# Two graph layers in one kernel: three of four turned tiles of x go through VectorE blocks and DRAM instead of TensorE

## The chip, the cores and the metric

The kernel runs on one Trainium2 chip, on all 8 cores. Each core takes 8 of the 64 graphs and the cores exchange nothing. The time is the device time of the slowest core, in microseconds (us). A core has five engines that run side by side: TensorE (PE, matrix products and transposes), VectorE (DVE), ScalarE (ACT), GpSimd (POOL) and SyncE (SP), which here only issues DMAs. They meet through semaphores alone, and each works through its own instructions in order.

## The reference

A graph has 128 nodes and 384 features, so x of a graph is one 128 x 384 tile. Two layers run one after the other, each with a residual and a layer norm:

```
layer 0:  q,k,v = x Wq, x Wk, x Wv + bv          12 heads of 32
          a = softmax(q k^T / sqrt(384) + adj)   masked where a whole row of logits is 0
          x1 = layernorm(x + (a v) Wo + bo)
layer 1:  the same attention with 8 heads of 48 and biases on q, k, v
          h  = alpha1 * rms(x1 + attention) + gamma1
          y  = alpha2 * rms(h + silu(h W1 + b1) W2 + b2) + gamma2     W1: 384 x 1536
          out = layernorm(x1 + y)
```

All of it is in float32. The kernel writes each float32 operand of a product as a rounded high part plus the rest (low part) and multiplies high by high, high by low and low by high, so a product costs three passes and each operand has to be split in two.

## The kernel before

The 8 graphs of a core form two groups of 4. Work goes in 16 steps n: step n attends graph n % 8 in layer n // 8. Four phases of 4 steps share the projections: phase ph projects K, Q and V for 4 graphs together. A projection needs x with the features on the partitions (xT, 384 x 512, as three chunks c of 128 x 512), while attention, residual and norm leave it with the nodes on the partitions (x_nat). So x is turned four times:

- Turn 1 at step 5, for phase 2 (graphs 0 to 3 of layer 1): `turn_x(2)`, read by ScalarE in `high` and by VectorE in `evacuate`, where kind is "X". Projection K of phase 2 is what waits for it.
- Turn 2 at step 9, for phase 3 (graphs 4 to 7): the same functions.
- Turn 3 at step 13 (TURN_STEP), h of the first group for W1: `turn_h(0, c)`, `high_h`, `low_h`. `first(0, 0)` waits for it.
- Turn 4 after `second(0, 2)`, h of the second group: `turn_h(1, c)`. `first(1, 0)` waits for it, one `second` later.

A turn is 12 TensorE transposes of 128x128 into three PSUM banks (three chunks, four graphs), then per chunk a ScalarE copy that rounds (high part) and a VectorE subtraction (low part). The consumer on TensorE waits per chunk: its matmuls on chunk 0 start when chunk 0 is split.

The order of each engine is written out by hand: tables EARLY, MIDDLE, BEFORE and AFTER say at which place of a step a projection or a turn stands, and the loops over n follow them. On TensorE a step is: scores of n+1 (`score`), turn, projections, `output(n-1)`, projections, `turn_probs(n)`, projections, `attend(n)`. `output(n)` waits for `low_o(n)` on VectorE, the last thing of VectorE's step; ScalarE's step ends with `high_o(n)` and then `high_w`, a split of a weight that was loaded (at step 4 the weight V1). VectorE's step begins with `add_adjacency(n+1)`. POOL's `finish(n)` writes the normed tile into x_nat and raises fin_ready. SyncE's loop issues the weight loads of LOAD_AT, each of which waits until the staging area is free, and stores of x1 for the last residual.

After the 16 steps comes the feed forward part: `first(t, m)` makes chunk m (12 of them) of the hidden layer for group t, ScalarE and VectorE apply silu and split (`silu`, `split_gate`, order GATE), `second(t, g)` multiplies by W2. Part of W2 (w24) lies in xT, behind h; `xT_free` tells that `second(0, 3)` has read it and turn 4 may overwrite it.

## Time and profile before

| | us |
|---|---|
| median of 3 runs | 274.33 |
| lowest and highest | 274.2, 274.83 |
| profiled execution, its own time | 274.4 |
| span of its slowest core (core 1), first to last instruction | 272.5 |
| outside the span | 1.9 |
| TensorE busy | 259.5 (95% of the span) |
| VectorE, ScalarE, GpSimd busy | 180.6, 158.7, 151.8 (66%, 58%, 56%) |
| DMA moved | 20.58 MB, mean 76 GB/s |

The page says for each engine how long its instructions ran, and follows the chain of work that ended last back from the last instruction. TensorE's granted clock was 0.991 of full speed on this core. All times in the text are us from the start of the span. A gap in front of an instruction is followed, in brackets, by what released it.

### The profile page before, as it was taken

The numbers are of one execution on the slowest core, as the hardware profiler recorded it, in microseconds if no ns is written. First come the engines' busy times: TensorE is split into PE (matmuls) and PEld (weight loads), VectorE is DVE, ScalarE is ACT, GpSimd is POOL, SyncE is SP. The second block draws the span as 40 slices with busy tenths as digits, with TensorE's granted clock in tenths as the row PEclk, the third lists the DMA queues.
The fourth block names the chain that finished last, engine by engine and source line by source line (L and its number), as shares of the span: only waits on it lengthen the run. The fifth ranks groups of instructions, "written<-read, shape, count | busy, mean of one in ns | idle before, by whom it ended". The sixth has DMA issues, their size and how long they took to land.

```text
span 272.5 us, 6095 instructions; the slowest of 8 cores (270.9 to 272.5 us)
## 1 busy us (share of the span) xinstructions
PE 259.5 (95%) x2080; PEld 228.7 (84%) x2080; DVE 180.6 (66%) x608; ACT 158.7 (58%) x480; POOL 151.8 (56%) x182
## 2 busy tenths in 40 slices
PE   1999999999999999999999999999999999999990
PEld 1789887899888799888899888788999988899980
DVE  2448977999997967737685664588564664326664
ACT  3447977998899678484855985698100267530000
POOL 1005655687767785678779779549931436003331
PEclk9999999999999999999999999999999999999996
DMA  6989654004513320600013003505011012000011
GB/s 126 245 222 267 118 143 149 2 1 120 147 8 111 125 49 32 188 17 4 2 34 116 29 1 89 124 23 169 5 58 60 11 47 61 0 0 2 30 49 37
DMA packets 17102, 20.58 MB, mean 76 GB/s; under 512 B 3376, under 2 KB 16304, under 8 KB 17072
## 3 DMA queue, kind: packets, MB, share of 16 engines
q1 hardware_dynamic: 17072, 20.20, 26.9%
q8 instruction: 17, 0.28, 0.4%
q14 instruction: 13, 0.11, 0.2%
HBM read 17.05 MB, written 3.15 MB: 74 GB/s over the span
## 4 chain that ended last, share of the span: by engine, by line
PE 95%; DMA 1%; DVE 1%; issue 1%; POOL 0%; ACT 0%; POOLq 0%; SPq 0%; DVEq 0%
PE bank L630 18%; PE bank L610 18%; PE bank L480 14%; PE bank L477 10%; PE bank L576 9%; PE bank L546 6%; PE bank L507 6%; PE bank L522 4%; PE bank L560 4%; DMA stage<-in_L_gnn_Wk_dram 1%; PE bank L566 1%; PE bank L533 1%; PE bank L493 1%; PE bank L587 1%; POOL z_scalars L1198 0%
## 5 line engine op out<-in xcount | busy, mean ns | idle before, releaser
L724 ACT ACTIVATE probs<-scores,neg_max 128x128 f32<-128x128 f32 x160 | 62.2, 395 | 11.8 <-DVE neg_max L917 10.2
L610 PE MATMUL bank<-xT,w_slot 128*128 128x512 f32 x216 | 51.2, 393 | 0.0
L1152 POOL TENSOR_TENSOR probs<-probs,weight 128x512 f32<-128x512 f32 x40 | 40.6, 1041 | 17.5 <-DVE weight L938 15.0
L610 PEld LDWEIGHTS bank<-xT,w_slot 128*128 128x128 f32 x216 | 40.1, 188 | 8.6 <-issue 0.4
L917 DVE CUSTOM_DVE_ANT_0 scores<-bank,adj 128x128 f32<-128x128 f32 x160 | 35.0, 286 | 0.4 <-PE bank L522 0.3
L724 ACT ACTIVATION_READ_ACCUMULATOR probs<-scores,neg_max 128x1 f32 x160 | 30.8, 193 | 0.0
L736 ACT ACTIVATE pT<-bank 128x512 f32<-128x512 f32 x40 | 21.1, 590 | 11.7 <-PE bank L546 11.7
L480 PE MATMUL bank<-xT,w_slot 128*128 128x512 f32 x108 | 27.0, 397 | 0.0
L975 DVE TENSOR_TENSOR gT<-bank,gT 128x512 fp32r<-128x512 f32 x24 | 16.2, 689 | 16.1 <-ACT gT L775 15.9
L1198 POOL TENSOR_TENSOR z_scalars<-z_scalars,minus_half 128x1 f32<-128x1 f32 x8 | 6.4, 798 | 33.5 <-DVE z_scalars L990 33.5
L480 PEld LDWEIGHTS bank<-xT,w_slot 128*128 128x128 f32 x108 | 19.7, 188 | 4.0
L477 PE MATMUL bank<-w_slot,xT 128*128 128x384 f32 x108 | 21.6, 345 | 0.0
L862 DVE SCALAR_TENSOR_TENSOR w_slot<-stage,w_slot 128x1152 fp32r<-128x1152 f32 (+1 forms) x16 | 18.3, 1146 | 3.8 <-ACT w_slot L689 3.8
L507 PE MATMUL bank<-xT,w_slot 128*128 128x512 f32 x54 | 15.3, 453 | 5.5 <-DVE w_slot L1016 5.5
L546 PE MATMUL bank<-ident,probs 128*128 128x128 f32 x160 | 20.2, 273 | 0.0
L630 PE MATMUL bank<-w_slot,gT 128*128 128x384 f32 x108 | 20.2, 335 | 0.0
L770 ACT ACTIVATE bank<-bank,b_c 128x512 f32<-128x512 f32 x19 | 12.5, 659 | 13.1 <-PE bank L610 13.1
L546 PEld LDWEIGHTS bank<-ident,probs 128*128 128x128 f32 x160 | 18.4, 141 | 1.3 <-issue 0.3
L630 PEld LDWEIGHTS bank<-w_slot,gT 128*128 128x128 f32 x108 | 18.9, 188 | 0.2
L477 PEld LDWEIGHTS bank<-w_slot,xT 128*128 128x128 f32 x108 | 18.4, 188 | 0.7
L507 PEld LDWEIGHTS bank<-xT,w_slot 128*128 128x128 f32 x54 | 12.1, 226 | 8.3 <-issue 5.4
L630 PE MATMUL bank<-w_o,gT 128*128 128x384 f32 x96 | 17.9, 334 | 0.0
(128 smaller groups left out, 520.2 us busy)
## 6 DMA issues: line engine op xcount, KB each, us to landing
stage<-in_L_gnn_w_dram SPq DMA_DIRECT2D x8, 576.0 KB, 4.5
x_nat<-in_x_dram SPq DMA_DIRECT2D x2, 768.0 KB, 15.2
x<-x_nat SPq DMA_DIRECT2D x8, 192.0 KB, 3.5
v<-x SPq DMA_DIRECT2D x8, 192.0 KB, 2.7
out_dram<-xb SPq DMA_DIRECT2D x7, 192.0 KB, 1.9
probs<-in_x_turned_dram SPq DMA_DIRECT2D x3, 256.0 KB, 6.6
pT<-in_x_turned_dram SPq DMA_DIRECT2D x1, 768.0 KB, 13.0
stage<-in_L_gnn_Wk_dram SPq DMA_DIRECT2D x3, 192.0 KB, 6.8
```

The source lines that it names most:

```text
L477: mm = pe.matmul(dst[:, 0:D], x_T[ph][:, a, c, i * P:(i + 1) * P], w[:, b, c, :], start=k == 0, stop=k == len(todo) - 1)
L480: mm = pe.matmul(dst, w[:, a, c, i * P:(i + 1) * P], x_T[ph][:, b, c, :], start=k == 0, stop=k == len(todo) - 1)
L507: mm = pe.matmul(bank[:, BANK_OF[kind, 0, i], :], w_slot[:, slot, a, c, i * P:(i + 1) * P], xT[:, b, c, :], start=c == 0 and k == 0, stop= ...
L546: mm = pe.transpose(s_bank[:, q, j * P:(j + 1) * P], probs[:, n % 2, q * HB + j, :], ident[:, :])
L576: mm = pe.matmul(o_bank[:, 0:D], oT[:, a, c, :], w_o[n // N][:, b, c, :], start=k == 0, stop=k == len(todo) - 1)
L610: mm = pe.matmul(f_banks[F_AT[k]], w[:, a, c, (m % PIECE) * P:(m % PIECE + 1) * P], xT[:, b, c, :], start=i == 0, stop=i == len(todo) - 1)
L630: mm = pe.matmul(s_bank[:, n % 3, 0:D], gT[:, m, a, g * P:(g + 1) * P], place[:, b, at, :], start=m == order[0] and i == 0, stop=m == orde ...
L724: op = act.activation(probs[:, n % 2, h, :], scores[:, h, :], ACT.Exp, scale=-1.0, bias=neg_max[:, n % 2, h:h + 1], accum_out=row_sum[:, n ...
L736: act.activation(pT[:, q * HB:(q + 1) * HB, :].rearrange("p h k -> p (h k)"), s_bank[:, q, :], ACT.Copy).then_inc(pT_ready, 1)
L862: dve.scalar_tensor_tensor(out=dst[:, LOW], in0=staged, scalar=scale, in1=dst[:, HIGH].bitcast(F32), op0=ALU.mult, op1=ALU.subtract).then_ ...
L917: op = dve.tensor_tensor_reduce(out=scores[:, h, :], in0=s_bank[:, j, c * P:(c + 1) * P], in1=adj[:, n % N, :], scale=-1.0, scalar=HIGHEST ...
L1152: pool.tensor_tensor(probs[:, n % 2, hs, :], probs[:, n % 2, hs, :], weight[:, n % 2, hs].unsqueeze(2).to_broadcast([P, HB, P]), ALU.mult) ...
```

## The change

Of the 16 tiles that the four turns take, 13 (list TURNED: the first three graphs of turns 1 to 3, all four of turn 4) are no longer transposed by TensorE. For each of them VectorE turns the 128x384 tile in blocks of 32x32 (`turn_blocks`, one instruction); SyncE writes the blocks to DRAM with four DMAs whose contiguous runs are 32 floats, 128 bytes (`store_blocks`), which puts them in their places of the turned tile; it waits for these, and reads the turned tile back (`load_turned`, rows of 128 floats), into the third staging area (early_x) or, for turn 4, into parts of scores and probs (late_x). TensorE transposes only the last graph of turns 1 to 3, into one bank. The splits read accordingly: for turns 1 to 3 one ScalarE copy and one VectorE subtraction of 128x1152 from the staging area (`high_early`, `low_early`), then one each of 128x384 from PSUM; K of the phase waits for all of it at once. Turn 4 keeps its three pairs of 128x512, now from SBUF. Since early_x takes the staging area of the weight w13, that load moves from step 10 to step 14.

```diff
-        EARLY[s0], BEFORE[s0], AFTER[s0] = [("X", ph, c) for c in range(DC)], [("K", ph, 0), ("K", ph, 1)], [("K", ph, 2)]
+        EARLY[s0], BEFORE[s0], AFTER[s0] = [("X", ph, 0)], [("K", ph, 0), ("K", ph, 1)], [("K", ph, 2)]
...
+TURNED = [n for n in range(0, STEPS) if n % G < G - 1 or n // G == PHASES - 1]
+BLOCK_NO = {n: i for i, n in enumerate(TURNED)}
...
+    x_again = nc.dram_tensor("x_again", [STEPS, D, P], F32, kind="Internal").ap()
...
+        early_x = stage[:, 2, :, :]
+        late_x = [scores[:, 0:4, :].rearrange("p h k -> p (h k)"), scores[:, 4:8, :].rearrange("p h k -> p (h k)"),
+                  probs[:, 0, 0:4, :].rearrange("p h k -> p (h k)")]
+        def blocks_at(n):
+            if n < N:
+                return squares[:, :]
...
+        def early_cols(a):
+            return xT[:, a, :, 0:(G - 1) * P]
+        def last_cols(a):
+            return xT[:, a, :, (G - 1) * P:TOK]
...
         LOAD_AT = {1: ["K1"], 2: ["Q1"], 3: ["V1"], 4: ["O1"], 6: ["w10"], 7: ["w11"], 9: ["w12"],
-                   10: ["w13"], 11: ["w20"], 12: ["w23"], 14: ["w21"], 15: ["w22"]}
+                   11: ["w20"], 12: ["w23"], 14: ["w21", "w13"], 15: ["w22"]}
...
+            def store_blocks(n):
+                sp.wait_ge(blocks_made, BLOCK_NO[n] + 1)
+                places = x_again[n].rearrange("(e b) (i a) -> i b e a", b=32, a=32)
+                for i in range(P // 32):
+                    sp.dma_start(places[i], blocks_at(n)[32 * i:32 * (i + 1), :].rearrange("b (e a) -> b e a", a=32)).then_inc(blocks_stored[n % G], 16)
+            def load_turned(n):
+                ph, cols = n // G, slice((n % G) * P, (n % G + 1) * P)
+                sp.wait_ge(blocks_stored[n % G], 64 * stores_of(n))
+                src = x_again[n].rearrange("(c p) k -> p c k", p=P)
+                if n < N + G:
+                    sp.dma_start(early_x[:, :, cols], src).then_inc(early_loaded[ph], 16)
+                else:
+                    for c in range(DC):
+                        sp.dma_start(late_x[c][:, cols], src[:, c, :]).then_inc(early_loaded[ph], 16)
...
+                if n - 2 in TURNED and n - 2 < N + G:
+                    move_x(n - 2)
                 for name in LOAD_AT.get(n, []):
...
             load_w("w25")
+            for n in range(N + G, STEPS):
+                store_blocks(n)
+            for n in range(N + G, STEPS):
+                load_turned(n)
...
             def turn_x(ph):
-                for last in (False, True):
-                    pe.wait_ge(fin_ready, G * (ph - 1) - (0 if last else 1))
-                    for c in range(DC):
-                        use = ("X", ph, c)
-                        if not last:
-                            wait_emptied(pe, EMPTIED_BEFORE[use])
-                        for g in range(G - 1, G) if last else range(G - 1):
-                            mm = pe.transpose(bank[:, BANK_OF[use], g * P:(g + 1) * P],
-                                              x_nat[:, (ph % GROUPS) * G + g, c * P:(c + 1) * P], ident[:, :])
-                        if last:
-                            mm.then_inc(j_ready, 1)
+                use = ("X", ph, 0)
+                wait_emptied(pe, EMPTIED_BEFORE[use])
+                pe.wait_ge(fin_ready, G * (ph - 1))
+                for c in range(DC):
+                    mm = pe.transpose(bank[:, BANK_OF[use], c * P:(c + 1) * P],
+                                      x_nat[:, (ph % GROUPS) * G + G - 1, c * P:(c + 1) * P], ident[:, :])
+                mm.then_inc(j_ready, 1)
...
-            for c in range(DC):
-                turn_h(1, c)
             second(0, 3)
...
                 if kind == "X":
+                    high_early(ph - GROUPS, ("V", 0 if ph == GROUPS else GROUPS, G - 1))
                     act.wait_ge(j_ready, USE_NO[use] + 1)
-                    act.activation(xT[:, HIGH, i, :], src, ACT.Copy).then_inc(high_done, 1)
+                    act.activation(last_cols(HIGH), last_turned(src), ACT.Copy).then_inc(high_done, 1)
...
+            def high_early(ph, last_use_of_xT):
+                act.wait_ge(early_loaded[ph], 16 * (G - 1))
+                act.wait_ge(j_ready, USE_NO[last_use_of_xT] + 1)
+                act.activation(early_cols(HIGH), early_x, ACT.Copy).then_inc(early_high, 1)
...
+            def high_second_h(c):
+                act.wait_ge(early_loaded[PHASES - 1], 16 * DC * G)
+                act.wait_ge(xT_free, 1)
+                act.activation(xT[:, HIGH, c, :], late_x[c], ACT.Copy).then_inc(hT_high, 1)
...
                 if kind == "X":
+                    low_early(ph - GROUPS)
                     dve.wait_ge(high_done, HIGH_NO[use] + 1)
-                    op = dve.tensor_tensor(xT[:, LOW, i, :], src, xT[:, HIGH, i, :].bitcast(F32), ALU.subtract)
+                    op = dve.tensor_tensor(last_cols(LOW), last_turned(src), last_cols(HIGH).bitcast(F32), ALU.subtract)
...
+            def turn_blocks(n):
+                dve.wait_ge(fin_ready, n + 1)
+                if n < N + G and BLOCK_NO[n] > 0:
+                    held_by = n - 2 if n >= N else TURNED[BLOCK_NO[n] - 1]
+                    if held_by in TURNED and (held_by < N) == (n < N):
+                        dve.wait_ge(blocks_stored[held_by % G], 64 * stores_of(held_by))
...
+                dve.transpose(blocks_at(n), x_nat[:, n % N, :]).then_inc(blocks_made, 1)
+            def low_early(ph):
+                dve.wait_ge(early_high, ph + 1)
+                dve.tensor_tensor(early_cols(LOW), early_x, early_cols(HIGH).bitcast(F32), ALU.subtract)
...
                 if not ahead:
                     low_o(n)
+                if n - 1 in TURNED and n - 1 < N + G:
+                    turn_blocks(n - 1)
...
                 if k == 1:
                     residual(STEPS - 1)
                     moments(STEPS - 1)
+                if k in (3, 4, 5, 8):
+                    turn_blocks(N + G + (3, 4, 5, 8).index(k))
```

What stands in a row on ScalarE at turn 1, between the exponentials of step 4 and those of step 5, before:

```order
L724 ACTIVATE probs,row_sum<-scores,neg_max 128x128 x2
L743 ACTIVATE oT<-bank 128x384 [waits op_ready,pv_ready]
L689 ACTIVATE w_slot<-stage 128x1152 [waits j_ready,loaded_V1]
L700 ACTIVATE xT<-bank 128x512 [waits j_ready] x3
L724 ACTIVATE probs,row_sum<-scores,neg_max 128x128 [waits t_ready,s_read]
```

and after (L809 is `high_o`, L754 the split of V1, L816 the copy in `high_early`, L766 the copy of the last graph):

```order
L790 ACTIVATE probs,row_sum<-scores,neg_max 128x128 x2
L809 ACTIVATE oT<-bank 128x384 [waits op_ready,pv_ready]
L754 ACTIVATE w_slot<-stage 128x1152 [waits j_ready,loaded_V1]
L816 ACTIVATE xT<-stage 128x3x384 [waits j_ready,early_loaded0]
L766 ACTIVATE xT<-bank 128x3x128 [waits j_ready]
L790 ACTIVATE probs,row_sum<-scores,neg_max 128x128 [waits t_ready,s_read]
```

Three equal copies became one of 1152 columns and one of 384; both stand behind the split of V1, as the three did.

VectorE at the end of step 3, from the weight of step 4's softmax on, before (L943 is `low_o`, L917 `add_adjacency`):

```order
L934 RECIPROCAL inv_sum<-row_sum 128x12 [waits exp_done]
L938 SCALAR_TENSOR_TENSOR weight<-row_abs,inv_sum 128x12 [waits abs_done,inv_ready]
L889 TENSOR_TENSOR rows<-bank,bv_b 128x384 [waits j_ready]
L943 TENSOR_TENSOR oT<-bank,oT 128x384 [waits o_high_done]
L917 ISA scores,neg_max<-bank,adj 128x128 [waits exp_done,abs_done,s_ready,bias_scaled,vectors_loaded1]
```

and after:

```order
L1012 RECIPROCAL inv_sum<-row_sum 128x12 [waits exp_done]
L1016 SCALAR_TENSOR_TENSOR weight<-row_abs,inv_sum 128x12 [waits abs_done,inv_ready]
L967 TENSOR_TENSOR rows<-bank,bv_b 128x384 [waits j_ready]
L1021 TENSOR_TENSOR oT<-bank,oT 128x384 [waits o_high_done]
L1054 STREAM_TRANSPOSE squares<-x_nat 128x384 [waits blocks_stored1,fin_ready]
L995 ISA scores,neg_max<-bank,adj 128x128 [waits exp_done,abs_done,s_ready,bias_scaled,vectors_loaded1]
```

The block transpose of tile 2 stands between `low_o(3)` and `add_adjacency(5)`; the same happens at the end of steps 1, 2, 5, 6, 7, 9, 10 and 11.

TensorE at turn 1, from the last scores of step 6 to the projection K of phase 2, before (L576 is `output(4)`, L480 the projection):

```order
L522 MATMUL bank<-third_rows 128x128 x3
L493 MATMUL bank<-ident,x_nat 128x128 [waits dve_emptied,fin_ready]
L493 MATMUL bank<-ident,x_nat 128x128 x2
L493 MATMUL bank<-ident,x_nat 128x128 [waits dve_emptied]
L493 MATMUL bank<-ident,x_nat 128x128 x2
L493 MATMUL bank<-ident,x_nat 128x128 [waits dve_emptied]
L493 MATMUL bank<-ident,x_nat 128x128 x2
L493 MATMUL bank<-ident,x_nat 128x128 [waits fin_ready]
L493 MATMUL bank<-ident,x_nat 128x128 x2
L576 MATMUL bank<-w_slot,oT 128x384 [waits o_low_done,w_low]
L576 MATMUL bank<-w_slot,oT 128x384 x8
L480 MATMUL bank<-xT,w_slot 128x512 [waits dve_emptied,w_low]
```

and after:

```order
L592 MATMUL bank<-third_rows 128x128 x3
L564 MATMUL bank<-ident,x_nat 128x128 [waits fin_ready,dve_emptied]
L564 MATMUL bank<-ident,x_nat 128x128 x2
L646 MATMUL bank<-w_slot,oT 128x384 [waits o_low_done,w_low]
L646 MATMUL bank<-w_slot,oT 128x384 x8
L554 MATMUL bank<-xT,w_slot 128x512 [waits dve_emptied,w_low]
```

Nine of the twelve transposes are gone, and nothing else has moved on TensorE here.

## Rows read from the trace of the kernel before

**Rows 1.** The page: busy time of TensorE, and the chain by engine.

```profile
PE 259.5 (95%) x2080; PEld 228.7 (84%) x2080; DVE 180.6 (66%) x608; ACT 158.7 (58%) x480; POOL 151.8 (56%) x182
PE 95%; DMA 1%; DVE 1%; issue 1%; POOL 0%; ACT 0%; POOLq 0%; SPq 0%; DVEq 0%
```

**Rows 2.** The chain in order of time, some pieces: start, us, what.

```profile
70.82 1.46 PE bank L493 x12
...
79.64 2.07 PE bank L480 x9
...
83.39 2.28 PE bank L480 x9
...
208.06 1.31 PE bank L587 x12
```

**Rows 3.** Timeline around turn 1: start, us, engine, line, operation [idle before, releaser].

```profile
63.57 0.55 DVE L943 TENSOR_TENSOR oT<-bank,oT 128x384 fp32r<-128x384 f32 x1
...
71.27 1.17 ACT L689 ACTIVATE w_slot<-stage 128x1152 fp32r<-128x1152 f32 x1
71.68 0.55 DVE L943 TENSOR_TENSOR oT<-bank,oT 128x384 fp32r<-128x384 f32 x1
...
72.32 1.55 ACT L700 ACTIVATE xT<-bank 128x512 fp32r<-128x512 f32 x3
72.37 1.83 PE L576 MATMUL bank<-w_slot,oT 128*128 128x384 f32 x9
...
72.94 1.89 DVE L878 TENSOR_TENSOR xT<-bank,xT 128x512 fp32r<-128x512 f32 x3 [0.38 <-ACT xT L700]
74.04 4.29 PE L480 MATMUL bank<-xT,w_slot 128*128 128x512 f32 x18
```

**Rows 4.** Windows: length, busy of PE, PEld, DVE, ACT, POOL; clock, DMA share, GB/s.

```profile
61.00:69.00 8.00, 8.00 (x91) 7.27 (x95) 7.90 (x35) 6.79 (x28) 6.43 (x9) 1.00 0.39 102
```

**Rows 5.** Timeline around turn 2.

```profile
102.54 0.56 DVE L943 TENSOR_TENSOR oT<-bank,oT 128x384 fp32r<-128x384 f32 x1 [0.18 <-ACT oT L743]
...
109.82 0.49 ACT L743 ACTIVATE oT<-bank 128x384 fp32r<-128x384 f32 x1 [0.84 <-PE bank L566]
...
112.05 1.58 ACT L700 ACTIVATE xT<-bank 128x512 fp32r<-128x512 f32 x3 [1.73 <-PE bank L493]
...
113.63 0.62 PE L480 MATMUL bank<-xT,w_slot 128*128 128x512 f32 x2
```

**Rows 6.** Timeline around turn 3.

```profile
141.66 1.00 POOL L1181 TENSOR_TENSOR x_nat<-x_nat,gamma_b 128x384 f32<-128x384 f32 x1
...
151.35 1.88 DVE L965 TENSOR_TENSOR xT<-bank,xT 128x512 fp32r<-128x512 f32 x3
...
153.16 2.33 PE L610 MATMUL bank<-xT,w_slot 128*128 128x512 f32 x9
```

**Rows 7.** Timeline from the end of the first feed forward group to turn 4.

```profile
190.68 0.69 DVE L975 TENSOR_TENSOR gT<-bank,gT 128x512 fp32r<-128x512 f32 x1 [0.90 <-ACT gT L775]
191.74 1.50 DVE L1082 TENSOR_TENSOR xT<-stage,xT 128x1152 fp32r<-128x1152 f32 x1 [0.36 <-ACT xT L689]
...
193.86 1.72 PE L630 MATMUL bank<-xT,gT 128*128 128x384 f32 x9
...
211.06 1.58 ACT L751 ACTIVATE xT<-bank 128x512 fp32r<-128x512 f32 x3 [19.35 <-PE bank L630]
```

**Rows 8.** Stores of x1, one line's instructions: issue to landing.

```profile
DMA to landing us min/median/max: 1.9/3.5/5.3
```

**Rows 9.** DMA issues: what, count, KB each, median us to landing.

```profile
v<-x SPq DMA_DIRECT2D x8, 192.0 KB, 2.7
```

**Rows 10.** DMA queue in 30 to 32 us: packets, MB, share of 16 engines.

```profile
q1 hardware_dynamic: 997, 0.05, 39.6%
```

**Rows 11.** The same in 82 to 84 us.

```profile
q1 hardware_dynamic: 498, 0.72, 95.9%
```

**Rows 12.** Timeline of SyncE: an issue of a load of 128x3x384.

```profile
34.15 0.43 SPq L396 DMA_DIRECT2D stage<-in_L_gnn_wk_dram  x1
```

More of the change, by code:

```diff
@@ L93, in out_parts, with stores_of @@
     return [slice(0, D)] if n < N - 1 else [slice(0, D // 2), slice(D // 2, D)]
+def stores_of(n):
+    return sum(m <= n and m % G == n % G for m in TURNED)
 def at_least(eng, sem, value):
@@ L208, in build, with last_turned @@
         w2_extra = sb("w2_extra", [P, 2, 2, D], F32R)
+        early_x = stage[:, 2, :, :]
[5 more added lines that the diff above has]
+            if n < N + G:
+                heads = (pT, scores)[n % 2][:, 8:11, :]
+            else:
+                heads = (pT[:, 0:3, :], pT[:, 3:6, :], probs[:, 1, 0:3, :], probs[:, 1, 3:6, :])[n % G]
+            return heads.rearrange("p h k -> p (h k)")
+        def early_cols(a):
+            return xT[:, a, :, 0:(G - 1) * P]
+        def last_cols(a):
+            return xT[:, a, :, (G - 1) * P:TOK]
+        def last_turned(b):
+            return b[:, 0:D].rearrange("p (c k) -> p c k", c=DC)
         held = [adj[:, 0:G, :].rearrange("p g k -> p (g k)")] + [
@@ L225, in build @@
         o_bank = bank[:, 7, :]
-        turn_bank = [[j_bank[:, c, :] for c in range(DC)], [o_bank, s_bank[:, 3, :], j_bank[:, 0, :]]]
+        turn_bank = j_bank[:, 0, :]
         f_banks = [j_bank[:, i, :] for i in range(JB)] + [s_bank[:, 3, :]]
@@ L270, in build @@
         x1_stored = sem("x1_stored")
+        blocks_made = sem("blocks_made")
+        blocks_stored = [sem(f"blocks_stored{g}") for g in range(G)]
+        early_loaded = [sem(f"early_loaded{ph}") for ph in range(PHASES)]
+        early_high = sem("early_high")
         turned = sem("turned")
@@ L403, in store_x1, with move_x @@
                 sp.dma_start(x1[n], x_nat[:, n, :]).then_inc(x1_stored, 16)
+            def store_blocks(n):
[7 more added lines that the diff above has]
+                src = x_again[n].rearrange("(c p) k -> p c k", p=P)
+                if n < N + G:
+                    sp.dma_start(early_x[:, :, cols], src).then_inc(early_loaded[ph], 16)
+                else:
+                    for c in range(DC):
+                        sp.dma_start(late_x[c][:, cols], src[:, c, :]).then_inc(early_loaded[ph], 16)
+            def move_x(n):
+                store_blocks(n)
+                if n == TURNED[0]:
+                    sp.wait_ge(w_low, W_NO["V0"])
+                elif n == G:
+                    wait_emptied(sp, ("X", GROUPS, 0))
+                elif n == N:
+                    wait_emptied(sp, ("X", GROUPS + 1, 0))
+                load_turned(n)
             for c in range(DC):
@@ L434, in _ @@
                     load_vector("b2_b", b2, 2)
+                if n - 2 in TURNED and n - 2 < N + G:
+                    move_x(n - 2)
                 for name in LOAD_AT.get(n, []):
+                    if name == "w13":
+                        sp.wait_ge(hT_low, 1)
                     load_w(name)
@@ L446, in _ @@
             load_w("w25")
+            for n in range(N + G, STEPS):
+                store_blocks(n)
+            for n in range(N + G, STEPS):
+                load_turned(n)
             for n in range(N):
@@ L474, in project @@
                         else:
[L475 removed]
+                            wait_emptied(pe, ("X", ph, 0))
                     if kind == "V":
@@ L578, in output, with turn_h @@
                 mm.then_inc(op_ready, 1)
-            def turn_h(t, c):
-                pe.wait_ge(fin_ready, N + G * (t + 1))
+            def turn_h():
+                pe.wait_ge(fin_ready, N + G)
                 wait_emptied(pe, *all_of("V", PHASES - 1))
-                if t == 1:
-                    pe.wait_ge(y_ready, STEPS)
-                for g in range(G):
-                    mm = pe.transpose(turn_bank[t][c][:, g * P:(g + 1) * P], x_nat[:, t * G + g, c * P:(c + 1) * P], ident[:, :])
+                for c in range(DC):
+                    mm = pe.transpose(turn_bank[:, c * P:(c + 1) * P], x_nat[:, G - 1, c * P:(c + 1) * P], ident[:, :])
                 mm.then_inc(turned, 1)
@@ L607, in first @@
                     if (a, b) == PARTS[0]:
-                        pe.wait_ge(hT_low, t * DC + c + 1)
+                        pe.wait_ge(hT_low, 1 if t == 0 else c + 2)
                     mm = pe.matmul(f_banks[F_AT[k]], w[:, a, c, (m % PIECE) * P:(m % PIECE + 1) * P], xT[:, b, c, :],
@@ L672, in _ @@
             second(0, 2)
-            for c in range(DC):
-                turn_h(1, c)
             second(0, 3)
@@ L811, in _ @@
                 if n == TURN_STEP:
-                    for c in range(DC):
-                        high_h(0, c)
+                    high_first_h()
                 exps(EXPS_FIRST[n])
@@ L847, in _ @@
             for c in range(DC):
-                high_h(1, c)
+                high_second_h(c)
             for m in GATE[1]:
@@ L1042, in _ @@
                 if n == TURN_STEP:
-                    for c in range(DC):
-                        low_h(0, c)
+                    low_first_h()
                 if n > 0:
@@ L1089, in _ @@
             for c in range(DC):
-                low_h(1, c)
+                low_second_h(c)
             second_sum(2)
@@ L1183, in add_b2 @@
             def add_b2(t):
-                pool.wait_ge(turned, (t + 1) * DC)
+                pool.wait_ge(turned, 1)
+                pool.wait_ge(blocks_made, len(TURNED) if t == 1 else BLOCK_NO[N + G - 2] + 1)
                 for n in range(t * G, (t + 1) * G):
```

31 lines of the change are left out of this document (21 added, 10 removed).

## The prediction

> **What bounds the kernel now.** I read the page first: TensorE is busy for 259.5 of 272.5 us, and 95% of the chain of waits is TensorE [rows 1]. Whatever is taken off TensorE is a gain only as long as nothing else is late at that place. So I read the chain in order of time for the price of the turns, and then the timeline around each of the four turns, to see what else is ready at what moment.
>
> The chain gives 1.46 us for the twelve transposes of turn 1; turns 2 and 3 have the same 1.46, and turn 4 has 1.31 [rows 2]. The shorter number is the twelve without the start behind another form, 0.11 us each. Three transposes are left in turns 1 to 3, so each loses nine, 9 x 0.11 = 1.0 us, and turn 4 loses all 1.3. TensorE has 4.3 us less to do: with everything else hidden, 274.4 - 4.3 = 270.1.
>
> The reader is then to see in the timeline that turns 1 to 3 have two other paths that end at the same time as the transposes. At turn 1 VectorE ends the low part of o (step 4) at 72.23, and `output(4)`, which waits for it, starts at 72.37; the transposes ran from 70.8 to 72.3, under that wait [rows 2, 3]. ScalarE splits the weight V1 until 72.44 and only then copies X [rows 3]. At turn 2 the low part of o had come earlier and ScalarE was free at 110.31, and waited 1.73 us for the transposes [rows 5].
>
> **Turn 1.** Removing transposes gives nothing here: `output(4)` can't start before the low part of o. What counts is when K may start. Before, it starts when chunk 0 is split: one ScalarE copy and one VectorE pass after 72.32, at 74.04, and chunks 1 and 2 follow beneath its matmuls [rows 3]. Now it waits for everything: ScalarE's copy of 128x1152, 1.17 (the split of V1 is the same form [rows 3]), VectorE's subtraction of 128x1152, 1.50 (low part of w24, the same form and operands [rows 7]), VectorE's subtraction of 128x384 from PSUM, 0.55 (as low part of o [rows 3]), and about 0.1 between them: 3.3 us from ScalarE's start. ScalarE's own copy of the last graph lies beside VectorE's long pass.
>
> ScalarE's start moves too. VectorE is busy for 7.90 of 8.00 us from 61 to 69 [rows 4], and into this row of work the block transpose of tile 2 is put, behind the low part of o that ends at 64.1 [rows 3]. It delays the scores of step 5, ScalarE's exponentials wait for those, and ScalarE then runs without a gap into V1 and X. The trace shows no block transpose. It is no cheaper than nothing and, as one pass over 384 columns in SBUF, I bound it by 1.1 (twice the 0.55 of a 384 column pass) and take 0.55, the nearest row. Tiles 0 and 1 come in steps in which VectorE still had idle time, so I count one of three: 0.5. ScalarE starts at 72.4 + 0.5 = 72.9, K at 76.2 instead of 74.04: 2.1 us lost. The lower end (no shift, VectorE's pass at the rate of its three of 512, 1.89 x 1152/1536 = 1.4) is 72.4 + 3.1 = 75.5, 1.4 lost.
>
> **The way through DRAM.** From the block transpose on: four issues, 0.43 each as for a weight load of as many pieces [rows 12], so the last goes out 1.3 after the first; landing at least 1.9 after its issue, 3.5 in the median [rows 8]; one load of 192 KB, 2.7 [rows 9]. A tile is 384 x 4 = 1536 pieces of 128 bytes. Pieces of 4 bytes cost 0.396 x 2 us x 16 / 997 = 13 ns of an engine [rows 10], pieces of mostly 1.5 KB 0.959 x 2 x 16 / 498 = 62 ns [rows 11]. So 96 pieces on each of 16 engines are 1.2 us at the cheap end, hidden behind the issues, and 5.9 at the dear one. Together 6.0 at the low end (1.3 + 1.9 + 2.7 + 0.1), 10.6 at the high end (4.6 more, since 1.3 of the 5.9 lies beside the issues). 128 bytes are nearer to 4 than to 1500, but these are writes and share the rings with weight loads: I take 7.
>
> The reads of 4 bytes say that small pieces are cheap per piece. The Trainium skill (DMA: Bandwidth & Descriptors, Specifications) says that transfers under 512 bytes are not at line rate, because the engine reads, modifies and writes; no row here has such a write. By it a piece would cost about double, 2.4 us a tile, and the way 7 to 8 us.
>
> Turn 1: tile 2 is ready at 64.1 + 0.55 = 64.7 and back at 71.7, before 72.9. Nothing is added.
>
> **Turn 2.** Tile 6 is turned after the low part of o at 103.10 [rows 5], ready at 103.65, back at 110.65; ScalarE was free at 110.31. K then starts 3.3 later, at 113.95, instead of 113.63 [rows 5]: 0.3 lost, and the 1.0 of nine transposes is not got. With the quickest way 0; with the slowest 114.25 + 3.3 - 113.63 = 3.9 lost.
>
> **Turn 3.** VectorE can turn tile 10 only when POOL has finished it, at 142.66 [rows 6]; ready at 143.2, back at 150.2. VectorE is at the scores of step 14 until 151.35, when it took the first subtraction before [rows 6]; so 151.4 + 1.50 + 0.55 + 0.1 = 153.55, and `first(0, 0)` started at 153.16 [rows 6]: 0.4 lost. VectorE's wait for tile 10, 0.9 us, lies in a step in which it later waits for TensorE. Slowest way: 143.2 + 10.6 + 3.3 = 157.1, 3.9 lost.
>
> **Turn 4.** Here TensorE ran the transposes while the split waited 19.35 us for it [rows 7], so all 1.3 are saved. In exchange VectorE has four block transposes more among the gates, 2.2 us. It idled 0.90 and 0.36 there, and its low part of w24 ended at 193.24, 0.62 before TensorE read it at 193.86 [rows 7]: 1.9 us of cover, 0.3 left over. The data must be back when xT is free, at 211.06 less the 1.3 saved, 209.7 [rows 7]. Begun only behind the last gate, at 191.4 [rows 7], 16 stores and 12 loads take 28 x 0.43 + 1.9 + 2.7 = 16.6 us, until 208.0; most of them go out earlier. Net: 1.0 gained. At the dear end of a piece the stores take 4 x 5.9 = 23.6 instead of 6.9, and turn 4 would be up to 15 us late.
>
> **Nothing** is counted for w13, loaded at step 14 instead of 10 and split at the end of step 15, nor for the weight loads of steps 2 to 7 that stand behind a tile on SyncE's queue: the loads have a step or more, 8 us, before their splits. If that cover were gone a late load would cost its landing, some 5 us.
>
> Sum: + 2.1 + 0.3 + 0.4 - 1.0 = + 1.8, so 274.4 + 1.8 = 276.2. The profiled execution's own time was 274.4 (1.9 outside the span), 0.1 over the median of 274.33; I predict 276.2.
>
> **Rivals.** *The slow way.* If a small piece costs near what a large one does, the tiles come back late. At 30 ns a piece the way takes about 1.6 more than the 7 us: 1.6 more at turns 2 and 3 and 0.4 at turn 1, 279.8. At 62 ns turn 1 loses 64.7 + 10.6 - 72.9 = 2.4 more, turns 2 and 3 3.6 and 3.5 more than in the forecast, 285.7, and turn 4 would add up to 15 us. For it: nothing in the trace writes such pieces. Against it: the reads at 13 ns. The Trainium skill (VectorE: DVE Perf Modes, The three transpose paths) warns that a plain DMA whose strides do the transposing is 19 times slower than the crossbar if the destination stride is large; here runs of 32 numbers stay together, so I hold it for the far end of this rival, and no run here shows it.
>
> *No loss, no gain.* All lower ends together: 1.4 at turn 1, nothing at turns 2 and 3, the full 1.3 at turn 4, 274.5. For it: VectorE and ScalarE were often waiting for TensorE. Against: it needs each of them.
>
> *TensorE's lateness is absorbed (faster).* Place: the steps between turn 1 and the feed forward part. A group of nine behind attention takes 2.28, the same group elsewhere 2.07 [rows 2]; if such excess is waiting that the records show as busy, a TensorE that comes 2.8 us late (turns 1 to 3) finds its operands there and makes it up. Wholly absorbed, only turn 4 is left: 274.4 - 1.0 = 273.4. It decides from 2.3 us absorbed on. Against it: it is ten such groups at 0.2 at best, and the chain names no waits there.
>
> **How the numbers follow.** My forecast with its own range, 275.2 to 278: 0.55. Slow way: 0.2. No loss: 0.14. Absorbed: 0.11. The likeliest gives the time, 276.2. The range goes from 274.2 to 281: it leaves out most of the 0.11 below and the far part of the slow way, about 0.06, above. A difference of 0.2%, 0.5 us, is about what a measurement of this kernel can tell from none. Faster than that: 0.11. Within it: 0.13. Slower: 0.76.
>
> **What would show it.** Right: at turn 1 TensorE idles some 1.5 us in front of K of phase 2, released by VectorE's last X subtraction, and `output(4)` starts with the low part of o; at turns 2 and 3 gaps of about 1.3 to 1.5 us, released by VectorE; 9 transposes of x in place of 48, and `second(0, 3)` directly behind `second(0, 2)`. A block transpose takes about 0.55. ScalarE waits under 1 us for early_x. Wrong: waits of ScalarE for early_x of several us (slow way); K of phase 2 within 0.5 us of where it was; a gap before a weight split; block transposes of 1 us or more, which would show as late scores in layer 0.

## The result and the profile after

| | before | after |
|---|---|---|
| median | 274.37 us (274.2 to 275.22) | 282.93 us (282.23 to 293.73) |
| ratio after/before | | 1.0285 (1.0266 to 1.0305) |
| profiled execution, its own time | 274.4 | 282.29 |
| spans of the eight cores in it | 270.9 to 272.5 | 274.9 to 280.5 |

The forecast was 276.2 with a range to 281.0. The kernel is about 8 us slower than before and outside the range. Ratios, and all spans of cores below, leave out executions in which one die ran at a lower clock throughout (the two longest of after are such).

From the page of after, the slowest core (core 2), answering to [rows 1]: busy time, packets, and two kinds of DMA issue (count, KB each, median us to landing). Then two of its cores.

```profile
PE 258.4 (92%) x2041; PEld 225.3 (80%) x2041; DVE 186.7 (67%) x618; ACT 158.7 (57%) x477; POOL 153.0 (55%) x182
DMA packets 43231, 25.71 MB, mean 92 GB/s; under 512 B 24512, under 2 KB 42432, under 8 KB 43200
...
stage<-x_again SPq DMA_DIRECT2D x9, 192.0 KB, 3.4
...
x_again<-squares SPq DMA_DIRECT2D x24, 48.0 KB, 2.2
...
core 2: 280.5 us, clock 0.987
core 3: 274.9 us, clock 0.991
```

TensorE has 1.1 us less to do, yet the span is 8.0 longer. The time is in TensorE's gaps, and it differs by 5.6 us between two cores that run the same program. TensorE's waits on core 2 (total us, times, longest):

```profile
PE bank L554 <- DVE xT L956: 5.6, 2, 4.3
...
PE bank L678 <- DVE xT L1063: 1.7, 1, 1.7
...
PE bank L698 <- DVE xT L1188: 0.3, 1, 0.3
```

L554 is the projection of K and Q and waits at turns 1 and 2; L678 is `first`, turn 3. The timeline of turn 1 answers to [rows 3]: start, us, engine, line, operation [idle before, releaser].

```profile
72.27 1.17 ACT L754 ACTIVATE w_slot<-stage 128x1152 fp32r<-128x1152 f32 x1
...
73.33 1.17 ACT L816 ACTIVATE xT<-stage 128x1152 fp32r<-128x1152 f32 x1
...
73.65 4.16 POOL L1258 TENSOR_TENSOR probs<-probs,weight 128x512 f32<-128x512 f32 x3 [1.46 <-DVE weight L1016]
...
74.53 1.38 DVE L1058 TENSOR_TENSOR xT<-stage,xT 128x1152 fp32r<-128x1152 f32 x1 [0.96 <-ACT xT L816]
75.83 0.55 DVE L956 TENSOR_TENSOR xT<-bank,xT 128x384 fp32r<-128x384 f32 x1
76.52 2.74 PE L554 MATMUL bank<-xT,w_slot 128*128 128x512 f32 x11 [1.32 <-DVE xT L956]
```

Turn 1 goes as forecast: ScalarE comes from the weight V1, copies 1152 columns, VectorE follows, K of phase 2 starts at 76.52 instead of 74.04. Turn 2 answers to [rows 5], with SyncE's queue ahead of it:

```profile
101.46 0.38 SPq L455 DMA_DIRECT2D stage<-x_again  x1
101.88 0.49 SPq L433 DMA_DIRECT2D stage<-in_L_gnn_w_dram  x1
102.42 0.48 SPq L440 DMA_DIRECT2D x<-x_nat  x1
102.94 0.87 SPq L436 DMA_DIRECT2D bv_b<-in_L_gnn_alpha_dram  x1
103.86 0.97 SPq L436 DMA_DIRECT2D bo_b<-in_L_gnn_gamma_dram  x1
...
105.53 0.57 DVE L1054 STREAM_TRANSPOSE squares<-x_nat 128x384 f32<-128x384 f32 x1
106.12 1.87 SPq L447 DMA_DIRECT2D x_again<-squares  x4
...
111.45 0.38 SPq L455 DMA_DIRECT2D stage<-x_again  x1
111.87 0.49 SPq L440 DMA_DIRECT2D x<-x_nat  x1
112.40 0.43 SPq L433 DMA_DIRECT2D stage<-in_L_gnn_w_dram  x1
...
116.45 1.16 ACT L816 ACTIVATE xT<-stage 128x1152 fp32r<-128x1152 f32 x1 [3.62 <-DMA stage<-x_again]
...
119.62 1.89 PE L554 MATMUL bank<-xT,w_slot 128*128 128x512 f32 x4 [4.25 <-DVE xT L956]
```

Tile 6 is turned at 106.1 and is back at 116.4: 10.3 us, not 7. Right ahead of its stores SyncE issued w11 (576 KB, the line at 101.88), an x1 store and two vectors (alpha2 and gamma2; the view shows them by their buffers); right behind its load another x1 store and w12. In the trace of before w11 was issued 11 us earlier:

```profile
90.63 0.38 SPq L396 DMA_DIRECT2D stage<-in_L_gnn_w_dram  x1
```

The next view has, for each stretch, its length, the busy time of TensorE, its weight loads, VectorE, ScalarE and GpSimd, then the granted clock, the DMA share and GB/s.

```profile
106.00:108.00 2.00, 2.00 (x14) 2.00 (x13) 1.77 (x17) 1.54 (x8) 1.29 (x2) 1.00 1.02 360
...
114.00:117.00 3.00, 1.37 (x8) 1.05 (x7) 0.00 (x0) 0.55 (x1) 2.60 (x3) 1.00 0.96 317
...
119.00:120.00 1.00, 0.38 (x1) 0.34 (x2) 1.00 (x7) 0.07 (x1) 0.00 (x0) 0.90 0.00 0
120.00:121.00 1.00, 1.00 (x4) 0.78 (x3) 1.00 (x11) 1.00 (x5) 0.00 (x0) 0.50 0.00 0
...
122.00:123.00 1.00, 1.00 (x3) 0.72 (x3) 0.23 (x2) 0.00 (x0) 1.00 (x1) 0.50 0.00 0
123.00:124.00 1.00, 1.00 (x5) 0.85 (x4) 0.00 (x0) 0.46 (x1) 0.90 (x3) 0.89 0.00 0
```

The DMA engines are full (share 1.02) while tile 6's blocks go out, and nearly full (0.96) while they come back. And after the 4.25 us gap TensorE's granted clock falls from 1.0 to 0.50, that is from 2.4 to 1.2 GHz, for 4 us: it runs 3 or 4 matmuls in a microsecond instead of 6 or more.

Turn 3, answering to [rows 6], and TensorE's only gap ahead of turn 4, answering to [rows 7]:

```profile
157.73 1.17 ACT L816 ACTIVATE xT<-stage 128x1152 fp32r<-128x1152 f32 x1 [0.97 <-DMA stage<-x_again]
...
159.03 1.00 POOL L1251 TENSOR_TENSOR xb<-x_nat,bo_b 128x384 f32<-128x384 f32 x1
...
159.07 2.19 DVE L1058 TENSOR_TENSOR xT<-stage,xT 128x1152 fp32r<-128x1152 f32 x1
...
161.87 1.40 PE L678 MATMUL bank<-xT,w_slot 128*128 128x512 f32 x5 [1.69 <-DVE xT L1063]
...
203.06 1.13 PE L698 MATMUL bank<-xT,gT 128*128 128x384 f32 x5 [0.30 <-DVE xT L1188]
```

For a measure of each turn I take intervals between TensorE's starts. From K of phase 2 to K of phase 3 it is 39.59 in before (74.04 to 113.63) and 43.10 here: 3.5 for turn 2. From there to `first(0, 0)` 39.53 and 42.25: 2.7, for turn 3 and the fallen clock. From `second(0, 0)` to `first(1, 0)` it is 26.32 (189.16 to 215.48) and 25.58 (197.86 to 223.44): turn 4 gives 0.74. With 2.5 at turn 1 that is 8.0, the growth of the span.

### The profile page after: what moved, and what is told of

Same layout as the page of the kernel before. It is cut to its first block and busy times, and to the rows that moved or that the text cites. A ratio compares the mean times of both kernels' runs of the same rounds, so it can differ in the third digit from the quotient of the medians.

```text
span 280.5 us, 6114 instructions; the slowest of 8 cores (274.9 to 280.5 us)
## 1 busy us (share of the span) xinstructions
PE 258.4 (92%) x2041; PEld 225.3 (80%) x2041; DVE 186.7 (67%) x618; ACT 158.7 (57%) x477; POOL 153.0 (55%) x182
## 5 line engine op out<-in xcount | busy, mean ns | idle before, releaser
L1258 POOL TENSOR_TENSOR probs<-probs,weight 128x512 f32<-128x512 f32 x40 | 41.8, 1070 | 20.3 <-DVE weight L1016 15.0
L678 PE MATMUL bank<-xT,w_slot 128*128 128x512 f32 x216 | 51.2, 393 | 1.7 <-DVE xT L1063 1.7
L678 PEld LDWEIGHTS bank<-xT,w_slot 128*128 128x128 f32 x216 | 40.0, 188 | 10.5 <-issue 2.3
L554 PE MATMUL bank<-xT,w_slot 128*128 128x512 f32 x108 | 28.8, 416 | 5.6 <-DVE xT L956 5.6
L554 PEld LDWEIGHTS bank<-xT,w_slot 128*128 128x128 f32 x108 | 20.8, 198 | 10.6 <-issue 6.2
L577 PE MATMUL bank<-xT,w_slot 128*128 128x512 f32 x54 | 15.2, 450 | 4.8 <-DVE w_slot L1119 4.8
L577 PEld LDWEIGHTS bank<-xT,w_slot 128*128 128x128 f32 x54 | 12.0, 224 | 7.6 <-issue 4.8
```

The costliest lines, as they stand in the source:

```text
L554: mm = pe.matmul(dst, w[:, a, c, i * P:(i + 1) * P], x_T[ph][:, b, c, :], start=k == 0, stop=k == len(todo) - 1)
L577: mm = pe.matmul(bank[:, BANK_OF[kind, 0, i], :], w_slot[:, slot, a, c, i * P:(i + 1) * P], xT[:, b, c, :], start=c == 0 and k == 0, stop= ...
L678: mm = pe.matmul(f_banks[F_AT[k]], w[:, a, c, (m % PIECE) * P:(m % PIECE + 1) * P], xT[:, b, c, :], start=i == 0, stop=i == len(todo) - 1)
L1258: pool.tensor_tensor(probs[:, n % 2, hs, :], probs[:, n % 2, hs, :], weight[:, n % 2, hs].unsqueeze(2).to_broadcast([P, HB, P]), ALU.mult) ...
```

## The experiments

My theory after the result: (1) what SyncE issues around tile 6 makes its way long; (2) the gap then drops the clock; (3) both differ from core to core, and the slowest of eight sets the time. Rival: small pieces are slow or VectorE's added work costs, on every core alike. The runs were made in four groups (e1 to e4, e5 to e8, e9 to e12, e13 to e16), each beside the kernel before on the same chip, and each ratio is to the before of its group. "Low" counts cores whose mean granted clock was under 0.9895, "median core" is the median span over all cores and runs.

| | ratio to before (95%) | median core | mean of slowest | low |
|---|---|---|---|---|
| before (beside e1 to e4) | | 271.8 | 273.2 | 0 of 136 |
| changed kernel, first timing | 1.0285 (1.0266 to 1.0305) | 276.1 | 280.7 | 5 of 24 |
| e5 changed kernel again | 1.0263 (1.0222 to 1.0305) | 275.6 | 280.4 | 7 of 32 |
| e1, e12 turn 4 alone | 0.9968 (0.9947 to 0.9989), 0.9965 (0.9952 to 0.9978) | 271.0, 271.1 | 272.4, 272.0 | 0 of 176 |
| e2 turn 1 alone | 1.0115 (1.0077 to 1.0154) | 274.4 | 276.2 | 2 of 48 |
| e3 turn 2 alone | 1.0196 (1.0166 to 1.0226) | 274.2 | 278.4 | 17 of 40 |
| e4 turn 3 alone | 1.0124 (1.0093 to 1.0155) | 273.2 | 276.5 | 13 of 48 |
| e6 SyncE's order | 1.0101 (1.0052 to 1.0149) | 275.0 | 275.9 | 0 of 32 |
| e7 way not waited for | 1.0107 (1.0067 to 1.0146) | 274.7 | 276.2 | 0 of 32 |
| e8 turn 2, gap filled | 1.0119 (1.0074 to 1.0163) | 274.0 | 276.4 | 2 of 48 |
| e9 order, three pieces | 1.031 (1.0265 to 1.0354) | 279.0 | 281.6 | 42 of 48 |
| e10 turns 2 and 4, three pieces | 1.0059 (1.0029 to 1.0088) | 272.6 | 274.7 | 34 of 96 |
| e11 side work alone | 1.0001 (0.9985 to 1.0017) | 272.0 | 273.1 | 0 of 88 |
| e13 w11 first | 1.0208 (1.0144 to 1.0272) | 275.2 | 278.9 | 4 of 32 |
| e14 hold later ones | 1.0159 (1.0106 to 1.0211) | 274.8 | 277.5 | 1 of 32 |
| e15 early split first | 1.0098 (1.0062 to 1.0134) | 274.0 | 275.8 | 2 of 40 |
| e16 turns 2 and 4, one piece | 0.9988 (0.9967 to 1.0009) | 271.5 | 272.6 | 0 of 80 |

**One turn at a time (e1 to e4, e12).** A set chooses which groups take the new way; the others keep the twelve transposes of before, and where turn 3 is one of these, w13 is loaded at step 10 as before.

```
+BLK = {3}            # e1, e12; {0}: e2; {1}: e3; {2}: e4
-TURNED = [n for n in range(0, STEPS) if n % G < G - 1 or n // G == PHASES - 1]
+TURNED = [n for n in range(0, STEPS) if n // G in BLK and (n % G < G - 1 or n // G == PHASES - 1)]
```

> Only the last turn of x (the last group of the second layer, turn 4) goes through block transposes and DRAM; turns 1 to 3 are TensorE's twelve transposes each, as before. My theory (each turn's price stands by itself, and the loss comes from turns 1 to 3): 0.75 us faster than the kernel before, 273.2 to 274.0 us against 274.4, since 12 transposes leave TensorE and a 0.3 us wait goes. Rival (the extra DMA traffic or the four block transposes on VectorE cost something of their own there too): no change or slower, 274.3 to 275.

> Only the first turn (tiles 0 to 3) goes through blocks and DRAM. My theory: the wait in front of the first projection of the second layer (one split piece of 1152 columns behind the last tile's, instead of three of 512 in a pipeline) costs 2.0 to 2.5 us and nothing gives it back: 276.4 to 276.9 us. Rival (the prices of the turns build on each other, so that one alone is mostly absorbed by slack later): under 1 us, 274.4 to 275.4.

> Only the second turn (tiles 4 to 7) goes through blocks and DRAM. My theory: tile 6's blocks are stored and loaded behind large transfers (a weight piece of 576 KB and two vectors), which SyncE issues late because they stand behind tile 5's move in its order; ScalarE waits 1 to 4 us for the load, TensorE idles 2 to 4 us and on some cores its clock falls afterwards, so 2.5 to 5.5 us: 277 to 280 us. Rival (the wait exists only because turn 1 had already moved all work 2.5 us late): as I first worked out, +0.3, 274.5 to 275.2.

> Only the third turn (tiles 8 to 11) goes through blocks and DRAM. My theory: +0.5 to +1.2 us (one piece of 1152 columns on VectorE beside GpSimd, behind a load that lands about 1 us late), 274.9 to 275.6 us. Rival (it costs like turn 1): +2 us or more, over 276.2.

> Turn 4 alone through blocks and DRAM once more, on the same chip as the three others. Both theories: ratio 0.995 to 0.999.

Turn 4 alone is faster than before, twice: the last quarter of the change is a gain. Turn 1 costs 2.6 us on the median core; by the ratio, 3.2, it missed my band. Turn 2 costs 5.4 by the ratio, though nothing had come late before it, which excludes the rival of e3. Turn 3 came out at 3.4, far over my 1.2, and is the rival's number; on the median core it is 1.4, and 13 of 48 cores have a low clock. Its way was long too: from the end of tile 10's block transpose to the landing of its load it took 7.4 to 9.3 us on the eight profiled cores of e4, and a weight piece of 576 KB had been issued about 3 us ahead of its stores. In the 18 counted runs of e3, e4, e5 and after, the slowest core is each time one with a low clock. In e3 the median of low cores is 276.8, of the others 273.2. The core with the longest gap of e3, core 2 (4.8 us), shows how long the fallen clock lasts; columns as in the windows above.

```profile
115.00:116.00 1.00, 0.00 (x0) 0.00 (x0) 1.00 (x2) 0.00 (x0) 0.00 (x0) 0.83 0.06 22
116.00:117.00 1.00, 0.39 (x1) 0.42 (x2) 1.00 (x6) 0.09 (x1) 0.00 (x0) 0.50 0.00 0
...
121.00:122.00 1.00, 1.00 (x4) 0.79 (x3) 0.00 (x0) 0.51 (x1) 0.92 (x2) 0.50 0.00 0
122.00:123.00 1.00, 1.00 (x5) 0.82 (x4) 0.00 (x0) 0.00 (x0) 0.36 (x1) 0.75 0.00 0
```

**Order, way and gap (e5 to e8).** e5 is the changed kernel. e6:

```
+                if n == N - 1:
+                    load_w("w11")                       # was behind move_x(5)
                 if n - 2 in TURNED and n - 2 < N + G:
                     move_x(n - 2)
+                if n == N:                              # was ahead of move_x(6)
+                    sp.wait_ge(early_loaded[1], 16 * (G - 1))
+                    ... alpha2, gamma2; then the x1 store and w12 as before
```

e7 lets `high_early` and `low_early` read `x_nat` for `stage` and wait for `fin_ready` only, so x is not turned; stores and loads stay. e8 is e3 with a filler ahead of K of phase 3:

```
+                    for i in range(12):
+                        pe.matmul(bank[:, BANK_OF["K", 3, 0], 0:D], w_slot[:, 4, HIGH, 0, 0:P], w_slot[:, 4, HIGH, 0, :], start=True, stop=True)
```

> The changed kernel once more, with all four turns through blocks and DRAM, for a baseline on the same chip as the next three and for the span and the granted clock of more cores. Both theories: ratio 1.026 to 1.032. My theory (each turn adds a wait to every core, and on some core of each run the granted clock then falls to half for some 4 to 6 us, and the slowest core sets the time): the median core is 4 to 4.5 us later than in the kernel before, and every run has at least one core whose mean clock is under 0.9895. Rival (the loss is the same on all cores): slowest core and median core rise alike.

> The changed kernel with SyncE's order around turn 2 altered: the weight piece w11 is issued ahead of tile 5's move, and the loads of alpha2 and gamma2, the x1 store of tile 6 and the piece w12 only when tile 6's turned columns have landed. My theory (tile 6's way is long because large transfers share the rings with it): way of tile 6 back to about 7 us, ScalarE's wait there under 1 us on all cores, TensorE's gap at turn 2 at 1 to 2 us instead of 1.3 to 4.3, whole kernel 1.5 to 3.5 us faster than the changed one, 279.5 to 281.5. Rival (the many 128-byte pieces themselves make the way long): unchanged within 0.7 us.

> The changed kernel, with all its block transposes, stores and loads, but the splits of turns 1 to 3 read the three tiles of x as they stand (not turned) and so wait only for the last of them to be finished, not for any DMA. What is left of the loss is the split in one piece of 1152 columns and VectorE's and the DMAs' side costs. My theory: turn 1 costs its 2 us still, turn 2 and 3 under 1 us each, fewer cores with a fallen clock; 277 to 279.5 us. Rival (the way costs nothing, all is the split and VectorE's added work): no change, 282 to 284. Rival (all is the way): 274 to 275.

> Only turn 2 through blocks and DRAM, as in the run with that turn alone, and in TensorE's gap ahead of the first projection of phase 3 twelve matmuls of 384 columns whose result is overwritten (some 1.9 us at full clock). My theory (a good part of what the slowest core pays is that its clock falls after the gap): fewer than 3 in 24 cores with a mean clock under 0.9895 instead of 17 in 40, and 1 to 2.5 us faster than turn 2 alone (ratio 1.010 to 1.016 instead of 1.0196), although cores whose gap was shorter than 1.9 us get up to 0.8 us later. Rival (the lateness is the DMA's alone, the clock costs nothing): same or up to 0.8 us slower than turn 2 alone, 1.019 to 1.023.

e5 repeats the first timing; its median core is 3.9 us later than before's, just under my 4 to 4.5, and each of its four runs has a low core. e6 moves no work and takes away 1.6% of the 2.6%, and all low clocks. That is 4.5 us on the slowest core, more than the 1.5 to 3.5 I expected. Its timeline on core 2, beside that of after above:

```profile
104.91 1.88 SPq L455 DMA_DIRECT2D x_again<-squares  x4
108.24 0.38 SPq L463 DMA_DIRECT2D stage<-x_again  x1
...
111.51 1.17 ACT L866 ACTIVATE xT<-stage 128x1152 fp32r<-128x1152 f32 x1
...
112.71 1.94 DVE L1125 TENSOR_TENSOR xT<-stage,xT 128x1152 fp32r<-128x1152 f32 x1 [0.39 <-ACT xT L866]
...
115.27 2.08 PE L571 MATMUL bank<-xT,w_slot 128*128 128x512 f32 x8 [1.09 <-DVE xT L1022]
```

The load goes out 3.3 us after the first store, not 5.3. Tile 6's way, from the end of its block transpose to the landing of its load, took 5.8 to 6.5 us on the eight cores, and 6.8 to 10.3 on those of after; ScalarE waits for no data on any core of e6. The interval over turn 2 is 39.98 on core 2 (75.29 to 115.27), 0.4 over before, and the eight cores lie within 0.04 of each other. e7, with the neighbours in place but no wait for the way, comes to the same time as e6, which waits: once the neighbours are gone, waiting for the way costs nothing. That excludes slow pieces. e8 shows the clock's part: with the gap filled, low cores go from 17 of 40 to 2 of 48, the mean interval after turn 2 from 40.61 to 39.64 on the profiled cores, and the ratio from 1.0196 to 1.0119, although TensorE does more.

**What is left (e9 to e11).** e9 and e10 have e6's order and split by chunk:

```
-                act.activation(early_cols(HIGH), early_x, ACT.Copy).then_inc(early_high, 1)
+                for c in range(DC):
+                    act.activation(early_cols(HIGH)[:, c, :], early_x[:, c, :], ACT.Copy).then_inc(early_high, 1)
```

with VectorE's subtraction cut the same way. e11 keeps TensorE's transposes at turns 1 to 3 and does the block transposes, stores and loads beside them.

> All four turns through blocks and DRAM, with SyncE's order altered as in the run before (large transfers kept off tile 6's way), and the early split of turns 1 to 3 in three pieces of 384 columns, so that VectorE subtracts the first while ScalarE copies the second. My theory (what was left at 1.010 is the split in one piece: 2.3, 0.4 and 1.15 us at turns 1 to 3): 0.6 to 0.9 us less at each of the three, median core 272.4 to 273.2, ratio 1.001 to 1.005. Rival (what is left is VectorE's added block transposes and the way itself): ratio stays at 1.008 to 1.012.

> Turns 2 and 4 through blocks and DRAM, with the altered order of SyncE and the split in three pieces; turns 1 and 3 as before. My theory: turn 2 costs 0.4 us in one piece and so nothing or -0.4 in three, turn 4 gives 0.75: ratio 0.994 to 0.998, as good as turn 4 alone or better. Rival (some core still waits for tile 6's way): 0.999 to 1.006.

> Turn 4 through blocks and DRAM; at turns 1 to 3 TensorE's twelve transposes as before, and beside them all the block transposes, stores and loads of the changed kernel in the altered order, whose data is not used. It prices the side work alone. My theory: 0.5 us at turn 1 (VectorE later by its block transposes), 0 to 0.3 at the others: 0.5 to 1.1 us over turn 4 alone, ratio 0.998 to 1.001. Rival (side work and traffic make most of the loss that was left at 1.010): ratio 1.006 to 1.010.

The three pieces failed against both of my theories: e9 is slower than e6 by 2.1%. e10 is at 1.0059 with 34 of 96 cores low, in the band of my rival, but not for its reason: on the profiled cores the way took at most 6.2 us and ScalarE did not wait for it. Core 2 of e9 at turn 1:

```profile
72.95 3.66 POOL L1339 TENSOR_TENSOR probs<-probs,weight 128x512 f32<-128x512 f32 x3 [1.47 <-DVE weight L1083]
73.19 3.85 DVE L1127 TENSOR_TENSOR xT<-stage,xT 128x384 fp32r<-128x384 f32 x3 [0.32 <-ACT xT L867]
...
77.65 1.73 PE L571 MATMUL bank<-xT,w_slot 128*128 128x512 f32 x6 [3.14 <-DVE xT L1023]
...
L1127 DVE TENSOR_TENSOR xT<-stage,xT x9: 508/1383/1397, 73.2 to 159.6; 128x384 fp32r<-128x384 f32 x9
```

The last row gives min/median/max in ns of the nine pieces: 508 when free, 1383 beside GpSimd. 384 columns then last as long as 1152 did (1.38 at turn 1 of after). They run in turns with GpSimd's three instructions, one each. Before, the same step read PSUM, and neither engine slowed the other (trace of before):

```profile
72.65 3.04 POOL L1152 TENSOR_TENSOR probs<-probs,weight 128x512 f32<-128x512 f32 x3 [1.46 <-DVE weight L938]
```

beside VectorE's 1.89 for three pieces of 512 [rows 3]; in after GpSimd's three took 4.16. The Trainium skill (SBUF — State Buffer, SBUF: two separate sides) says that VectorE, when it has two SBUF inputs, and GpSimd, when it reads SBUF, hold one port pair in turn, each for a whole instruction. These rows agree with it. The gap of 3.1 us costs once more: on all eight profiled cores of e9 the granted clock is at 0.50 for some of the 5 us after it, and the mean interval over turn 2 is 42.24 where e6 has 40.00.

e11 prices the side work at 0.9 to 1.0 us on the median core over turn 4 alone. In the kept traces K of phase 2 starts at 73.89 in the mean of its cores, at 73.44 in e12 and 73.32 in e1: about 0.5 is at turn 1, as forecast. From there on e11 and e1 take the same time within 0.05 in each interval, so these traces show nothing of the rest; where it lies stays open.

**Which neighbours, and turn 1 (e13 to e16).** e13 has only e6's line for w11, e14 only the rest of it. e15 is e6 with ScalarE's `high_w("V1")` moved behind the split of X at step 5. e16 is e10 with the split in one piece.

> The changed kernel with one edit: SyncE issues the 576 KB piece w11 ahead of tile 5's stores, not behind them. Theory A (w11 and the vectors behind it fill the rings while tile 6's blocks are stored): its stores land earlier by 1 to 1.6 us, TensorE's gap at turn 2 is 1.3 to 2.5 us, ratio 1.013 to 1.020, most of the gain of the full edit. Theory B (what delays is the x1 store and w12 beside tile 6's load): little gain, 1.023 to 1.028.

> The changed kernel with the other edit alone: alpha2, gamma2, tile 6's x1 store and w12 are issued only when tile 6's turned columns have landed; w11 stays behind tile 5's move. Theory A (w11 fills the rings): the vectors' part goes, about half of the gain, 1.017 to 1.024. Theory B (the transfers beside tile 6's load delay it): nearly all of the gain, 1.010 to 1.014.

> The kernel with all four turns and SyncE's altered order, and at turn 1 ScalarE splits the early columns of x ahead of its copy of the weight piece V1 (1.16 us) instead of behind it. Theory A (turn 1 costs what ScalarE's late start makes it cost): TensorE's gap ahead of phase 2 falls from 1.3 to 0.2 to 0.5 us, 0.8 to 1.1 us less in all, ratio 1.006 to 1.008. Theory B (the subtraction starts earlier but is then held by GpSimd's normalisation, as the three small pieces were): no gain, 1.009 to 1.012.

> Turns 2 and 4 through blocks and DRAM with SyncE's altered order and the split in one piece. Theory (turn 2 without the congestion costs the 0.3 to 0.4 us of the first prediction): 0.3 to 0.5 us over turn 4 alone, ratio 0.9975 to 0.999, and 1.2 to 2 us faster than the same with three pieces (1.0059). Rival (turn 2 costs more where turn 1 has not moved the work): over 1.001.

Both halves of e6's edit count: with neither, six of the eight profiled cores of e5 have an interval over 40.9 at turn 2, with e13 two, with e14 one, with both none. Both ratios fell between the bands of my theories A and B, and their intervals overlap, so which half is worth more stays open. In e15 TensorE's gap at turn 1 goes from 1.3 to between 0.25 and 0.28 on every profiled core, and the median core is 1.0 us shorter than in e6. Its core 4:

```profile
70.91 1.16 ACT L866 ACTIVATE xT<-stage 128x1152 fp32r<-128x1152 f32 x1
...
72.12 1.35 DVE L1128 TENSOR_TENSOR xT<-stage,xT 128x1152 fp32r<-128x1152 f32 x1
...
74.09 2.29 PE L571 MATMUL bank<-xT,w_slot 128*128 128x512 f32 x9 [0.25 <-DVE xT L1025]
```

On the whole kernel it doesn't show (1.0098, e6 1.0101, and I had expected 1.006 to 1.008): the slowest core of a run also carries chance, and two of 40 had a low clock; with five runs I can't separate that. e16 has 0.4 us over turn 4 alone on the median core (271.5 to 271.1). That is turn 2 without its neighbours, and what I had first forecast for it. e16 has one piece where e10 has three and is otherwise the same: 0.9988 with no low core, against 1.0059. Best of all versions is turn 4 alone, 273.9 us against 275.0 of before.

## Why the prediction was wrong

- **Turn 1, +2.1.** Right in mechanism, a little short in size: 2.5 on core 2, and in the mean of eight cores 2.4 in e6 and 3.0 in after (mean start of K of phase 2: 75.49 and 76.07, before 73.11). From ScalarE's start to K it took 3.2 on core 2 (73.33 to 76.52), and I had 3.3; ScalarE's start moved by 1.0 (72.32 to 73.33), and I had 0.5. The side work of e11 makes about 0.5 of that. A block transpose took 0.57; I had 0.55.
- **Turn 2, +0.3: the step that failed.** "I take 7" for the way was 6.0 for free rings and 1 for sharing them. Free rings give 5.8 to 6.5 (e6), so the first part was right; shared ones gave up to 10.3. I kept 10.6 as the high end, but for slow pieces, and they are fast: 781 packets of 128 bytes took 31.4% of 2 us, 98 to 100 us of after, 12.9 ns each, like the reads of [rows 10]. The Trainium skill (DMA: Bandwidth & Descriptors, Specifications) says that transfers under 512 bytes are read, modified and written; my estimate from it was about double for each piece, and this trace doesn't show that. What I left out is what SyncE issues next to the tile. w11 went out at 90.63 in before and at 101.88 in after, since move_x(5) now stands ahead of it and waits for a tile. The sentence that counts nothing "for the weight loads of steps 2 to 7 that stand behind a tile on SyncE's queue" looked only at when those loads are needed, not at whose rings they fill when they come late.
- **The clock, no term.** The sum held gaps of 1.3 to 1.5 us and no consequence of a gap. On core 2 it was 1.6 us: the interval after turn 2 is 42.25, and 40.66 on cores with no fall. With 3.5 it makes turn 2 cost 5.1 there.
- **Eight cores, no term.** I worked on one core. The median core of after is 4.3 us later than before, the slowest 7.5: chance gaps and clock falls differ by core and run, and the time takes the worst.
- **Turn 3, +0.4.** 1.15 on a core without a fall (40.68 for 39.53). Mis-sized: VectorE's pass took 2.19 instead of 1.50. It now reads SBUF and no longer PSUM, and starts at 159.07, 0.04 after an instruction of GpSimd that takes 1.00 (159.03); it seems to wait for that one to end.
- **Turn 4, -1.0.** -0.74, and e1 and e12 -0.9 in the whole kernel. The expected stall of 0.3 before w24's piece is there, 0.30.
- **Rivals.** The slow way is nearest in size (279.8 at 30 ns a piece, 285.7 at 62), and its cause is wrong: a piece took 12.9 ns. Nothing was absorbed: lateness is carried from turn 1 to the end.

So of the 2.6% of e5, 1.6 are the congestion at turn 2 with its clock falls (e5 less e6), and the other 1.0, some 2.8 us, is what e6 has left. By the intervals that is 2.4 + 0.4 + 1.15 - 0.74 = 3.2 us, for the split in one piece and the side work, less turn 4.
